# The last layer of a two-layer adaLN transformer kernel moves into the block of the softmax layer and FFN

## The chip, the core and the metric

The kernel runs on one core of a Trainium2 chip. The metric is the device time of one execution in microseconds (us); the median of several runs is compared. The engines are TensorE (PE in the profile, its weight loads PEld), VectorE (DVE), ScalarE (ACT), GpSimd (POOL) and SyncE (SP), which here only issues DMAs.

## The reference

Sixteen elements of 512 tokens by 256 channels go through two layers. Every half layer normalises x, scales and shifts it by its modulation, computes and adds the result times a gate.

```python
h = _layernorm(x) * (1 + ca) + sa
x = x + ga * _L0_attn_ref(h, ...)      # causal softmax attention, 16 heads
h = _layernorm(x) * (1 + cb) + sb
x = x + gb * _L0_ffn_ref(h, ...)       # W1, gelu, W2
...
x = x + ga * _L1_attn_ref(h, ...)      # causal linear attention, features elu + 1
...
# _L1_ffn_ref: h @ (W + up_aux @ (lora_up @ (lora_down @ down_aux))).T + b
x = x + gb * _L1_ffn_ref(h, ...)
```

## The kernel before, in words

The program has three blocks, one after the other: the setup (modulations, the FFN's weights summed from low-rank parts), the softmax layer with the FFN behind it (`softmax_and_ffn_phase`, whose programs end with the methods of class `Ffn`), and the last layer, linear attention and the low-rank linear map (`tail_phase`). A block has one program for each engine, written out by hand in the order in which that engine runs it; engines meet only by semaphores. Tiles of the second block have names with `soft_`, those of the third `lin_`, those that live through both `top_`. At the end of a block's memory (`Memory.__exit__`, lines 63 to 68) stand a barrier of all engines, a clearing of the block's semaphores and a second barrier. SyncE waits ahead of it until all 16 stores of the FFN have landed (line 1859).

Both phases run over the elements with a body per element, and work for the next ones is mixed into it. In `Ffn` a body has 8 steps j: TensorE makes a tile of W1 h (`up_tile`, line 1816), ScalarE its gelu (1795), VectorE splits that into two fp32r parts (1802, 1804), and TensorE adds the W2 product of a tile two steps older (1834). The last of these products go into two banks, which VectorE multiplies with the gate (140); GpSimd adds x (147) and SyncE stores (151). Inside the FFN's last body the last layer's first element is already normalised, transposed and split (`next_norm`), and its weights are split (`next_weights.split_piece`).

The tail runs bodies of 30 slots from a table `PLAN`, which sets the order on TensorE; the other engines' steps are due some slots later. Body -1 holds the first projections: "qk" 0 and 1 (line 1390) make q and k of 128 channels, ScalarE takes Exp (1151), VectorE makes lin_low and then lin_qT or lin_kT (1279, 1288). "v" 0 and 1 (1404) wait until the bank of the projection before is free, that is until VectorE has read it. Between them stand four small products (`whole_weight`, 1448 to 1455), and VectorE adds them to the base weight (1212). TensorE waits for that ahead of the first scores (1334), since they use the same banks. In body -1 VectorE also does parity (1189), the statistics of element 1 (201 to 213) and the bias rows (1199 to 1202), ahead of lin_low; ScalarE normalises element 1 (231) ahead of the first Exp. GpSimd starts the block with constants (1057 to 1075).

Of the kernel before, what the change touches and what calls it, by code (L numbers as in the profile page):

```python
# [8 lines left out]

# [7 lines left out]
ALU = mybir.AluOpType  # L17
# [7 lines left out]
P = 128  # L25
D = 256
# [11 lines left out]
HEADS4 = 4  # L38
NEG = -1e30
# [4 lines left out]
ds = bass.ds  # L44

# [66 lines left out]
class Stream:  # L112


    def __init__(self, m, x_in, x_out, gates, x, gated, gate):
        self.x_in, self.x_out, self.gates, self.n = x_in, x_out, gates, x_in.shape[0]
        self.x, self.gated, self.gate = x, gated, gate
        names = "x_loaded0 x_loaded1 gates_loaded gated_done x_done stored"
# [30 lines left out]
    def store(self, e, b):  # L149
        e.wait_ge(self.s["x_done"], 2 * (b + 1))  # L150
        e.dma_start(self.x_out[ds(b, 1)].rearrange("o p t d -> p (o t) d"),
                    self.x[:, ds(b, 1)].rearrange("p o t d -> p (o t) d")).then_inc(self.s["stored"], 16)
# [12 lines left out]
class Norm:  # L165


    def __init__(self, m, x_in, consts, scale, shift, tiles, name="ln", rows_of=None, stream=None, second=None):
# [12 lines left out]
        for signal in ("x_loaded", "bn_done", "aggregating", "mv_done", "veps_done", "rstd_done", "nmr_done", "normed",  # L181
# [121 lines left out]
def softmax_and_ffn_phase(nc, m, n, x_in, x_mid, x_out, weights, norm, gates, gates1, consts, late, summed, sums_stored,  # L303
                          mods1, tiles, next_weights, next_norm):
# [139 lines left out]

    with nc.Block() as block:

        @block.sync
        def _(e):
# [58 lines left out]
            ffn.sync(e)  # L507

        @block.gpsimd
        def _(e):  # L510
# [60 lines left out]
            ffn.gpsimd(e)  # L571

        @block.scalar
        def _(e):
# [80 lines left out]
            ffn.scalar(e)  # L655

        @block.vector
        def _(e):
# [89 lines left out]
            ffn.vector(e)  # L748

        @block.tensor  # L750
        def _(e):
# [138 lines left out]
            ffn.tensor(e)  # L890

def tail_phase(nc, m, n, x_in, x_out, weights, norm, gates, consts, w_t, bias, low_rank, gates2, mods2):
# [5 lines left out]
    wt = weights.parts  # L900
    qT = m.sb("qT", [P, C, S])
# [3 lines left out]
    vaug = m.sb("vaug", [P, T, C, 2, 4, 32])  # L905
    pT = [m.sb(f"pT{i}", [P, 4, S]) for i in range(2)]
    sums = m.sb("sums", [P, C, CHUNKS, 2, 4, 32])
    own = m.sb("own", [P, CHUNKS, 2, 4, 32])
    parity = m.sb("parity", [P, 2])
    tri = m.sb("tri", [P, P])  # L910
    h = norm.h[0]
    oT = m.sb("oT", [P, 2, S])
    rec = m.sb("rec", [P, T * 4])
    den = m.sb("den", [P, T * 4])
    on = m.sb("on", [P, T, D])
    aT = [m.sb(f"aT_{part}", [P, C, S], F32R) for part in ("hi", "lo")]
    xres = m.sb("xres", [P, T, D])
    gated = m.sb("gated", [P, T, D])
    gate = m.sb("gate", [P, D])
    ex = m.sb("ex", [P, S])  # L920
    low = m.sb("low", [P, 2, S])

    lora_down_t, down_aux, lora_up_t, up_aux_t = low_rank
    rank, dd, ud = lora_down_t.shape[1], lora_down_t.shape[0], lora_up_t.shape[1]
    w = [m.sb(f"wl_{part}", [P, C, D], F32R) for part in ("hi", "lo")]
# [1095 lines left out]
```

## Time and profile before

| | us |
|---|---|
| median of 3 runs (lowest, highest) | 1973.63 (1973.22, 1978.65) |
| the profiled execution | 1977.43 |
| its span, first to last instruction | 1975.6 |

Of the span TensorE is busy 1870.4 us (95%), VectorE 1397.6 (71%), ScalarE 1067.3 (54%) and GpSimd 545.0 (28%). The granted clock of TensorE is 0.975 of full speed in the mean. Full speed, 1.00 in the profile, is 2.4 GHz; the other level, 0.50, is 1.2 GHz. The profiled execution lies 1.83 us above its span and 3.80 us above the median. Matmul ends are modelled, and a busy TensorE is not TensorE at its peak. The idle time that a row gives in brackets is that of the engine right before this instruction, and the arrow names what ended it.

### The profile page before, as it was taken

The numbers are of one execution on the slowest core, as the hardware profiler recorded it, in microseconds if no ns is written. First come the engines' busy times: TensorE is split into PE (matmuls) and PEld (weight loads), VectorE is DVE, ScalarE is ACT, GpSimd is POOL, SyncE is SP. The second block draws the span as 40 slices with busy tenths as digits, with TensorE's granted clock in tenths as the row PEclk, the third lists the DMA queues.
The fourth block names the chain that finished last, engine by engine and source line by source line (L and its number), as shares of the span: only waits on it lengthen the run. The fifth ranks groups of instructions, "written<-read, shape, count | busy, mean of one in ns | idle before, by whom it ended". The sixth has DMA issues, their size and how long they took to land. (4 is left out here: it accounts for less than half of the span.)

```text
span 1975.6 us, 50062 instructions
## 1 busy us (share of the span) xinstructions
PE 1870.4 (95%) x16538; PEld 1514.4 (77%) x16538; DVE 1397.6 (71%) x4193; ACT 1067.3 (54%) x2005; POOL 545.0 (28%) x802
## 2 busy tenths in 40 slices
PE   7988999999999999999899999996999999999995
PEld 5876677677777677776589999995788888888885
DVE  5547788788878787888566666665576767767663
ACT  3534666666666666666533333332566656566662
POOL 0033222222222222223212111112133343433423
PEclk9997999999999999999999999998999999999998
DMA  8955454454544444455231111101211111110101
GB/s 216 239 137 90 91 100 98 95 98 98 99 95 97 95 98 95 97 101 109 76 129 43 53 53 42 42 22 51 68 41 56 36 69 35 57 46 35 58 26 46
DMA packets 72434, 159.61 MB, mean 81 GB/s; under 512 B 17918, under 2 KB 25559, under 8 KB 71767
## 3 DMA queue, kind: packets, MB, share of 16 engines
q1 hardware_dynamic: 70230, 157.35, 33.4%
q8 instruction: 57, 0.93, 0.2%
q10 hardware_dynamic: 2048, 0.53, 0.1%
q14 instruction: 99, 0.80, 0.1%
HBM read 79.62 MB, written 27.33 MB: 54 GB/s over the span
## 5 line engine op out<-in xcount | busy, mean ns | idle before, releaser
L675 DVE CUSTOM_DVE_ANT_0 soft_nat<-soft_nat,soft_neg_mask 128x512 f32<-128x512 f32 (+3 forms) x1024 | 480.3, 515 | 123.4 <-PE soft_nat L766 105.5
L583 ACT ACTIVATE soft_pT<-soft_st 128x512 f32<-128x512 f32 x640 | 375.2, 600 | 295.2 <-PE soft_st L781 282.1
L560 POOL TENSOR_SCALAR_AFFINE_SELECT soft_pT<-soft_pT 128x256 f32<-128x256 f32 (+1 forms) x384 | 177.7, 484 | 581.8 <-ACT soft_pT L583 543.9
L781 PE MATMUL soft_st<-soft_pack 97*128 97x512 f32 (+3 forms) x1024 | 295.9, 351 | 20.2 <-DMA soft_pack<-soft_mrow 9.6
L766 PE MATMUL soft_nat<-soft_pack 96*128 96x512 f32 (+3 forms) x1024 | 284.5, 340 | 9.1 <-DVE soft_mcol L675 4.8
L766 PEld LDWEIGHTS soft_nat<-soft_pack 96*128 96x128 f32 x1024 | 178.0, 194 | 63.3 <-issue 32.5
L781 PEld LDWEIGHTS soft_st<-soft_pack 97*128 97x128 f32 x1024 | 166.1, 191 | 56.2 <-ACT soft_pT L583 29.3
L1795 ACT ACTIVATE soft_g<-soft_st 128x512 f32<-128x512 f32 x128 | 76.3, 597 | 214.3 <-PE soft_st L1816 214.0
L797 PE MATMUL soft_pv<-soft_pT,soft_vaug 128*32 128x512 f32 (+3 forms) x2048 | 169.8, 450 | 1.5 <-ACT soft_oT L598 1.5
L675 DVE DVE_READ_ACCUMULATOR2_ANT soft_mcol<- 128x1 f32 x1024 | 145.4, 142 | 0.0
L1108 POOL TENSOR_SCALAR_AFFINE_SELECT lin_pT<-lin_pT 128x512 f32<-128x512 f32 x128 | 79.0, 638 | 238.4 <-ACT lin_pT L1134 238.2
L797 PEld LDWEIGHTS soft_pv<-soft_pT,soft_vaug 128*32 128x32 f32 x2048 | 54.6, 111 | 103.3 <-issue 97.6
L1802 DVE CAST soft_ffn_g_hi<-soft_g 128x512 fp32r<-128x512 f32 x128 | 58.3, 456 | 103.1 <-ACT soft_g L1795 103.0
L1245 DVE TENSOR_TENSOR lin_pT<-lin_st,lin_tri 128x512 f32<-128x512 f32 x128 | 82.0, 682 | 49.2 <-PE lin_st L1334 49.2
L1834 PE MATMUL soft_nat<-soft_ffn_w_hi,soft_ffn_g_hi 128*128 128x256 f32 x384 | 108.3, 282 | 1.2 <-DVE soft_ffn_w_lo L1787 1.2
L1834 PE MATMUL soft_nat<-soft_ffn_w_hi,soft_ffn_g_lo 128*128 128x256 f32 x384 | 108.4, 282 | 0.0
L1834 PE MATMUL soft_nat<-soft_ffn_w_lo,soft_ffn_g_hi 128*128 128x256 f32 x384 | 108.3, 282 | 0.0
L1804 DVE TENSOR_TENSOR soft_ffn_g_lo<-soft_g,soft_ffn_g_hi 128x512 fp32r<-128x512 f32 x128 | 103.2, 806 | 4.4
L1134 ACT ACTIVATE lin_pT<-lin_st 128x512 f32<-128x512 f32 x128 | 69.7, 599 | 42.2 <-PE lin_st L1334 42.1
L1139 ACT ACTIVATE lin_oT<-lin_pv 128x512 f32<-128x512 f32 x64 | 37.9, 592 | 97.8 <-PE lin_pv L1369 97.8
L217 POOL TENSOR_TENSOR soft_ffn_ln_rstd<-soft_ffn_ln_veps,top_minus_half 128x4 f32<-128x4 f32 x16 | 18.5, 1158 | 230.1 <-DVE soft_ffn_ln_veps L213 230.1
L1834 PEld LDWEIGHTS soft_nat<-soft_ffn_w_hi,soft_ffn_g_hi 128*128 128x128 f32 x384 | 72.9, 190 | 6.8 <-issue 1.4
(260 smaller groups left out, 4504.2 us busy)
## 6 DMA issues: line engine op xcount, KB each, us to landing
soft_pack<-soft_split SPq DMA_DIRECT2D x768, 64.0 KB, 2.4
set_raw<-in_ab SPq DMA_DIRECT2D x64, 320.0 KB, 15.0
top_ln_x<-x_after SPq DMA_DIRECT2D x17, 512.0 KB, 4.1
top_ln_x<-in_x SPq DMA_DIRECT2D x16, 512.0 KB, 3.6
soft_late<-in_x SPq DMA_DIRECT2D x16, 512.0 KB, 3.9
x_after<-soft_late SPq DMA_DIRECT2D x16, 512.0 KB, 2.9
soft_ffn_x<-x_after SPq DMA_DIRECT2D x16, 512.0 KB, 4.0
x_after<-soft_ffn_x SPq DMA_DIRECT2D x16, 512.0 KB, 2.9
```

The costliest lines, as they stand in the source:

```text
L560: e.affine_select(out=part, in_=part, pattern=[[0, part.shape[1]], [1, P]], compare_op=ALU.is_ge, fill=0.0, base=0, channel_multiplier=-1) ...
L583: e.activation(dst, bank[:], ACT.Exp, scale=float(HD) ** -0.5).then_inc(s[f"exp{i}_done"], 1)
L675: mm = e.tensor_tensor_reduce(bank[:, at:at + keys], bank[:, at:at + keys], neg_mask[:, S - keys:S], 1.0, LOWEST, ALU.add, ALU.max, cols[: ...
L766: mm = e.matmul(bank[:, at:at + keys], pack[0:MAX_ROW, 0, hd, P * t:P * t + P], pack[0:MAX_ROW, 1, hd, 0:keys], start=(i == 0), stop=True, ...
L781: mm = e.matmul(bank[:, at:at + S - P * t], pack[0:rows, 1, hd, P * t:P * t + P], pack[0:rows, 0, hd, P * t:S], start=True, stop=True, ski ...
L797: mm = e.matmul(pv[32 * hd:32 * hd + 32, P * j:S], vaug[par][:, j, 4 * G + hd, :], pT[G % 2][:, sl, at:at + S - P * j], start=(j == 0), st ...
L1108: e.affine_select(out=rows, in_=rows, pattern=[[0, T], [1, P]], compare_op=ALU.is_ge, fill=0.0, base=0, channel_multiplier=-1).then_inc(s[ ...
L1134: e.activation(pT[part % 2][:, i, :], st[i][:], ACT.Copy).then_inc(s["copied_act"], 1)
L1245: e.tensor_tensor(pT[part % 2][:, i, :].rearrange("p (t x) -> p t x", t=T), st[i][:].rearrange("p (t x) -> p t x", t=T), tri[:].rearrange( ...
L1795: e.activation(self.g32[:, j % 2, :], self.up[j % 2][:], ACT.Gelu_apprx_tanh).then_inc(s["gelu_done"], 1)
L1804: e.tensor_tensor(g[1][:, r, :], self.g32[:, j % 2, :], g[0][:, r, :].bitcast(F32), ALU.subtract).then_inc(s["g_lo_done"], 1)
L1834: mm = e.matmul(bank[:, t % 2 * D:(t % 2 + 1) * D], self.g[z][:, j % self.RING, t * P:(t + 1) * P], self.w[1][a][:, j, :], start=(i == 0 a ...
```

## The change

The last layer no longer has a block of its own. `tail_phase` returns the programs of the five engines and two more pieces, `loads` and `constants`; the block of softmax layer and FFN runs them behind the FFN's. The barriers, the clearing and SyncE's wait for all stores are gone from between. PSUM: the tail's score banks are `st` 0 and 1 and `nat` 1 and 2 of the older layers, its `gen` 2 is `nat` 0. SBUF: its tiles lie over those of the softmax layer and FFN. Where they lie over the x of the FFN's elements 0 to 12, a program waits until 13 stores have landed; the last three stores count on a semaphore of their own (`stored_last`), for which the first copies of scores and SyncE's body 1 wait. TensorE waits for all gelus and for the gated results of 15 elements, ahead of the first scores for all 16. SyncE issues the small weights and x of element 1, and GpSimd makes the constants, inside the FFN's last body. ScalarE normalises element 1 behind the second Exp. The semaphore `aggregating` is shared between all norms.

The diff without its shifted indentation, cut to its core:

```diff
@@ class Stream, store
+            self.s["stored_last" if isinstance(b, int) and b >= self.n - LAST else "stored"], 16)
@@ main_phase (before: softmax_and_ffn_phase)
+    m.tensors.close()
+    lin = Memory(nc, "lin")
+    tail = ffn.tail = tail_of(lin, ffn, [st[0], st[1], nat[1], nat[2]], pv, [*gen, nat[0]])
...
             ffn.sync(e)
+            tail.sync(e)
...
             ffn.tensor(e)
+            tail.tensor(e)
@@ tail_phase
+    def loads(e):
+        e.wait_ge(ffn.res.s["stored"], 16 * (n - LAST))
+        for dst, src in ((ldt[:], lora_down_t), (da[:], down_aux), (lut[:], lora_up_t), (uat[:], up_aux_t),
+                         (b32[0:1], bias), (b32[LO:LO + 1], bias), (base[:], w_t.rearrange("(c p) n -> p c n", p=P))):
+            e.dma_start(dst, src).then_inc(s["small_loaded"], 16)
...
-                if valid(b + 2, n):
+            if valid(b + 2, n) and not (isinstance(b, int) and b < 0):
                     norm.load(e, b + 2)
-                if isinstance(b, int) and b == -1:
-                    for dst, src in ((ldt[:], lora_down_t), (da[:], down_aux), (lut[:], lora_up_t), (uat[:], up_aux_t),
...
+            if isinstance(b, int) and b == 1:
+                e.wait_ge(ffn.res.s["stored_last"], 16 * LAST)
...
+    def constants(e):
+        e.wait_ge(ffn.res.s["stored"], 16 * (n - LAST))
...
+    def scalar(e):
+        e.wait_ge(ffn.res.s["stored"], 16 * (n - LAST))
...
-                    if slot_ in (18, 19, 20, 21) and valid(b + 2, n):
+                if slot_ in (18, 19, 20, 21) and valid(b + 2, n) and not (isinstance(b, int) and b < 0):
                         norm.normalise(e, b + 2, slot_ - 18)
...
+                            if isinstance(bb, int) and bb == 0 and part == 0:
+                                e.wait_ge(ffn.res.s["stored_last"], 16 * LAST)
...
                             e.activation(ex[:], bank[:], ACT.Exp).then_inc(s["ex_done"], 1)
+                        if isinstance(bb, int) and bb == 0 and part == 1:
+                            for t in range(T):
+                                norm.normalise(e, 1, t)
...
+    def vector(e):
+        e.wait_ge(ffn.res.s["stored"], 16 * (n - LAST))
...
+    def tensor(e):
+        e.wait_ge(ffn.s["gelu_done"], FT * n)
+        e.wait_ge(ffn.res.s["gated_done"], 2 * (n - 1))
...
                         if isinstance(b, int) and (b, part) == (0, 0):
                             e.wait_ge(s["whole_done"], 1)
+                        e.wait_ge(ffn.res.s["gated_done"], 2 * n)
@@ class Ffn, sync and gpsimd
+            if isinstance(b, int) and b == n - 1:
+                self.tail.loads(e)
+                self.next_norm.load(e, 1)
 
         bodies(e, n, body)
-        e.wait_ge(res.s["stored"], 16 * n)
...
+            if isinstance(b, int) and b == n - 1:
+                self.tail.constants(e)
```

The order of three engines at the border, before and after. Names in brackets are semaphores. In the kernel before, the third block's semaphores have the numbers, and so the names, of older ones, such as set_wm_loaded1.

TensorE, from the FFN's last product to the start of the last layer's second projection, before:

```order
L1834 MATMUL soft_pv<-soft_ffn_w_hi,soft_ffn_g_lo 128x256
L445 UNCONDITIONAL_BRANCH
L1325 UNCONDITIONAL_BRANCH [waits barrier_Pool_Activation_PE_DVE_SP_release]
L1390 MATMUL lin_gen<-top_ln_h_hi,top_w_hi 128x512 [waits top_lin_w_split,top_lin_ln_h_lo_done]
L1390 MATMUL lin_gen<-top_ln_h_hi,top_w_hi 128x512
L1390 MATMUL lin_gen<-top_ln_h_hi,top_w_lo 128x512 x2
L1390 MATMUL lin_gen<-top_ln_h_lo,top_w_hi 128x512 x2
L1390 MATMUL lin_gen<-top_ln_h_hi,top_w_hi 128x512 [waits top_lin_ln_h32_done]
```

and after:

```order
L1863 MATMUL soft_pv<-soft_ffn_w_hi,soft_ffn_g_lo 128x256
L1416 MATMUL soft_gen<-top_ln_h_hi,top_w_hi 128x512 [waits top_lin_ln_h_lo_done,top_lin_w_split,soft_ffn_gated_done,soft_ffn_gelu_done]
L1416 MATMUL soft_gen<-top_ln_h_hi,top_w_hi 128x512
L1416 MATMUL soft_gen<-top_ln_h_hi,top_w_lo 128x512 x2
L1416 MATMUL soft_gen<-top_ln_h_lo,top_w_hi 128x512 x2
L1416 MATMUL soft_nat<-top_ln_h_hi,top_w_hi 128x512 [waits top_lin_ln_h32_done]
```

The two branches with the barrier's wait are gone, and the first projection waits for the gelus and the gated results; the order is the same.

ScalarE, from the last gelus to the first lin_km, before:

```order
L1795 ACTIVATE soft_g<-soft_st 128x512 [waits soft_ffn_g_lo_done,soft_ffn_up_ready] x2
L445 UNCONDITIONAL_BRANCH
L1120 UNCONDITIONAL_BRANCH [waits barrier_Pool_Activation_PE_DVE_SP_release]
L231 ACTIVATE top_ln_n<-top_ln_x,top_lin_ln_nmr,top_lin_ln_rstd 128x256 [waits top_lin_ln_hT_ready,top_lin_ln_nmr_done]
L231 ACTIVATE top_ln_n<-top_ln_x,top_lin_ln_nmr,top_lin_ln_rstd 128x256 x3
L1151 ACT_TABLE_LOAD
L1151 ACTIVATE lin_ex<-lin_gen 128x512 [waits set_wm_loaded1]
L1151 ACTIVATE lin_ex<-lin_gen 128x512 [waits set_mods_done,set_wm_loaded1]
L1160 ACTIVATE lin_km<-lin_kT,lin_parity 128x512 [waits soft_ln_h_hi_done,set_gates_ready]
```

and after:

```order
L1824 ACTIVATE soft_g<-soft_st 128x512 [waits soft_ffn_g_lo_done,soft_ffn_up_ready] x2
L1171 ACT_TABLE_LOAD [waits lin_qk_ready]
L1171 ACTIVATE lin_ex<-soft_gen 128x512 [waits soft_ffn_stored]
L1171 ACTIVATE lin_ex<-soft_nat 128x512 [waits lin_low_done,lin_qk_ready]
L237 ACTIVATE top_ln_n<-top_ln_x,top_lin_ln_nmr,top_lin_ln_rstd 128x256 [waits top_lin_ln_hT_ready,top_lin_ln_nmr_done]
L237 ACTIVATE top_ln_n<-top_ln_x,top_lin_ln_nmr,top_lin_ln_rstd 128x256 x3
L1183 ACTIVATE lin_km<-lin_kT,lin_parity 128x512 [waits lin_parity_set,lin_feat_done]
```

The four normalisations of element 1 (top_ln_n) stood ahead of the table load and the two lin_ex and now stand between these and lin_km.

SyncE, around the FFN's last stores, before:

```order
L151 DMA x_after<-soft_ffn_x 128x1024 [waits soft_ffn_x_done] x3
L445 UNCONDITIONAL_BRANCH [waits soft_ffn_stored]
L1026 UNCONDITIONAL_BRANCH [waits barrier_Pool_Activation_PE_DVE_SP_release]
L188 DMA top_ln_x<-x_after 128x1024 [waits top_lin_ln_normed]
L1038 DMA lin_ldt<-in_lora_down_t 100x4
L1038 DMA lin_da<-in_down_aux 100x256
L1038 DMA lin_lut<-in_lora_up_t 4x50
L1038 DMA lin_uat<-in_up_aux_t 50x256
L1038 DMA lin_b<-in_bias 1x256 x2
L1038 DMA lin_base<-in_w_lin 128x2x256
L188 DMA top_ln_x<-x_after 128x1024 [waits top_lin_ln_normed] x2
```

and after:

```order
L155 DMA x_after<-soft_ffn_x 128x1024 [waits soft_ffn_x_done] x2
L1043 DMA lin_ldt<-in_lora_down_t 100x4 [waits soft_ffn_stored]
L1043 DMA lin_da<-in_down_aux 100x256
L1043 DMA lin_lut<-in_lora_up_t 4x50
L1043 DMA lin_uat<-in_up_aux_t 50x256
L1043 DMA lin_b<-in_bias 1x256 x2
L1043 DMA lin_base<-in_w_lin 128x2x256
L194 DMA top_ln_x<-x_after 128x1024 [waits top_lin_ln_normed]
L155 DMA x_after<-soft_ffn_x 128x1024 [waits soft_ffn_x_done]
L194 DMA top_ln_x<-x_after 128x1024 [waits top_lin_ln_normed] x2
```

The seven small loads and one load of top_ln_x now stand ahead of the last store, and the wait for all stores is gone. GpSimd's constants moved in the same way, ahead of its last two additions of the FFN. On VectorE the order is as before.

## Rows read from the trace of the kernel before

**Rows 1.** Timeline: start, us, engine, line, instruction; SyncE's stores of finished elements.

```profile
1548.95 0.37 SPq L1030 DMA_DIRECT2D out<-lin_gated  x1
...
1584.08 0.36 SPq L1030 DMA_DIRECT2D out<-lin_gated  x1
```

**Rows 2.** Timeline, end of the FFN and the barrier; in brackets idle time and releaser.

```profile
1361.20 0.28 PE L1834 MATMUL soft_pv<-soft_ffn_w_hi,soft_ffn_g_lo 128*128 128x256 f32 x1
...
1362.13 0.68 DVE L140 TENSOR_TENSOR soft_oT<-soft_pv,soft_pT 128x512 f32<-128x512 f32 x1
...
1364.80 0.34 SPq L151 DMA_DIRECT2D x_after<-soft_ffn_x  x1
...
1369.28 1.19 PE L1390 MATMUL lin_gen<-top_ln_h_hi,top_w_hi 128*128 128x512 f32 x2 [7.80 <-PEq L67]
```

**Rows 3.** Timeline, all engines, the last layer's first 14 us.

```profile
1369.09 0.74 POOL L1057 MEMSET lin_own<- 128x768 f32 x1 [4.32 <-POOLq L67]
...
1371.56 0.40 SPq L1038 DMA_DIRECT2D lin_base<-in_w_lin  x1
...
1373.46 0.42 DVE L1189 TENSOR_REDUCE lin_parity<-lin_own 128x2 f32<-128x256 f32 x1 [10.65 <-POOL lin_own L1066]
...
1375.11 0.44 POOL L1075 MEMSET lin_pick<- 1x128 f32 x2
...
1376.77 0.68 DVE L1202 TENSOR_TENSOR lin_bias_rows<-lin_b,lin_b_hi 1x512 fp32r<-1x512 f32 x1
...
1377.55 2.07 ACT L231 ACTIVATE top_ln_n<-top_ln_x,top_lin_ln_nmr,top_lin_ln_rstd 128x256 f32<-128x256 f32 x4 [19.74 <-POOL top_lin_ln_nmr L219]
1379.64 1.28 ACT L1151 ACT_TABLE_LOAD   x1
...
1381.57 0.43 DVE L1279 TENSOR_SCALAR lin_low<-lin_ex 128x512 f32<-128x512 f32 x1 [4.11 <-ACT lin_ex L1151]
...
1382.77 0.80 PE L1404 MATMUL lin_gen<-top_w_hi,top_ln_h_hi 128*128 128x256 f32 x2 [7.76 <-DVE lin_qT L1288]
```

**Rows 4.** Windows: stretch, length, busy (count) of PE, PEld, DVE, ACT, POOL, PEclk, DMA share, GB/s.

```profile
1369.30:1373.30 4.00, 4.00 (x10) 3.13 (x11) 0.00 (x0) 0.00 (x0) 3.52 (x9) 0.50 0.69 191
1375.00:1382.80 7.80, 0.04 (x2) 0.03 (x1) 3.39 (x13) 4.55 (x7) 1.74 (x5) 0.61 0.20 67
1382.80:1390.40 7.60, 7.60 (x28) 6.28 (x29) 1.68 (x4) 2.53 (x4) 0.00 (x0) 0.50 0.01 2
1390.40:1421.40 31.00, 26.76 (x408) 21.73 (x407) 19.49 (x44) 16.50 (x30) 7.07 (x10) 1.00 0.31 99
```

**Rows 5.** Timeline, up to the first scores.

```profile
1385.63 1.09 PE L1451 MATMUL lin_st<-lin_t,lin_lut 4*50 4x256 f32 x2
...
1389.51 1.57 PE L1455 MATMUL lin_st<-lin_uat,lin_t 50*128 50x256 f32 x4
...
1391.12 0.69 DVE L1212 TENSOR_TENSOR lin_whole<-lin_st,lin_base 128x512 f32<-128x512 f32 x1 [3.94 <-PE lin_st L1455]
...
1391.87 1.17 PE L1334 MATMUL lin_st<-lin_qT,lin_km 32*128 32x128 f32 x32 [0.31 <-DVE lin_whole L1212]
```

**Rows 6.** Timeline, a value projection of element 1, and what follows it.

```profile
1416.26 0.40 PE L1404 MATMUL lin_gen<-top_w_hi,top_ln_h_hi 128*128 128x256 f32 x2
...
1417.79 1.08 PE L1360 MATMUL lin_pv<-lin_pT,lin_vaug 128*32 128x128 f32 x32
```

**Rows 7.** Timeline and windows, TensorE in the drain.

```profile
1949.64 0.47 PE L1418 MATMUL lin_gen<-lin_bias_rows,lin_pick 128*128 128x512 f32 x1 [2.47 <-DVE lin_ln_h_lo L257]
...
1950.00:1952.00 2.00, 2.00 (x12) 2.00 (x11) 0.00 (x0) 0.00 (x0) 0.00 (x0) 0.56 0.00 0
```

**Rows 8.** Timeline and windows, FFN's last element.

```profile
1341.87 2.73 POOL L147 TENSOR_TENSOR soft_ffn_x<-soft_ffn_x,soft_oT 128x512 f32<-128x512 f32 x2 [2.72 <-DVE soft_oT L140]
...
1343.49 1.67 DVE L1804 TENSOR_TENSOR soft_ffn_g_lo<-soft_g,soft_ffn_g_hi 128x512 fp32r<-128x512 f32 x1
...
1346.14 0.69 DVE L1804 TENSOR_TENSOR soft_ffn_g_lo<-soft_g,soft_ffn_g_hi 128x512 fp32r<-128x512 f32 x1
...
1344.70:1357.80 13.10, 13.10 (x89) 12.00 (x88) 9.19 (x19) 4.42 (x7) 0.00 (x0) 1.00 0.10 41
```

More of the change, by code:

```diff
@@ L38 @@
 HEADS4 = 4
+LAST = 3
 NEG = -1e30
@@ L44 @@
 ds = bass.ds
+Programs = namedtuple("Programs", "sync gpsimd scalar vector tensor loads constants")
 def since(e, sem, n):
@@ L1478, in _ @@
-            elements(e, n, body, FIRST, n - 2)
+                mm.then_inc(s["v_ready"], 1)
+            if what == "hT2":
+                norm2.transpose(e, bb, part, bank)
+            if what == "out":
+                if part == 0:
+                    e.wait_ge(norm2.s["h_lo_done"], C * (bb + 1))
+                    if isinstance(bb, int) and bb == 0:
+                        e.wait_ge(s["wl_split"], 1)
+                        e.wait_ge(s["bias_split"], 2)
+                        e.wait_ge(s["picked"], 2)
+                e.matmul(bank[:], pick[:], bias_rows[:].rearrange("p r d -> p (r d)"), start=True, stop=False,
+                         skip_group_check=True)
+                for t in (2 * part, 2 * part + 1):
+                    for a, z in PASSES:
+                        for kc in range(C):
+                            mm = e.matmul(bank[:, t % 2 * D:(t % 2 + 1) * D], h2[z][:, kc, t * P:(t + 1) * P], w[a][:, kc, :],
+                                          start=False, stop=(a, z, kc) == (*PASSES[-1], C - 1), skip_group_check=True)
+                mm.then_inc(s["out_ready"], 1)
@@ new lines, in body @@
+        def body(b):
+            for j, (at, what, part, off, bank) in enumerate(plan_of(b)):
+                if not valid(b + off, n) or (what == "hT" and isinstance(b, int) and b == -1):
+                    continue
+                if bank is not None:
+                    bank_free(e, j, b)
+                if what == "scores":
+                    if isinstance(b, int) and (b, part) == (0, 0):
+                        e.wait_ge(s["whole_done"], 1)
+                        e.wait_ge(ffn.res.s["gated_done"], 2 * n)
+                    scores(b, part)
+                elif what == "values":
+                    values(b, part)
+                    before(b, part)
+                elif what == "kv":
+                    states(b + off, part, gen[bank])
+                else:
+                    shared(what, part, b + off, gen[bank])
+                if isinstance(b, int) and b == -1:
+                    whole_weight(what, part)
@@ L1481, in setup_phase @@
+        elements(e, n, body, FIRST, n - 2)
+    return Programs(sync, gpsimd, scalar, vector, tensor, loads, constants)
 def setup_phase(nc, m, n, c_in, wmod_in, logits_in, consts, mods, gates, ab, late, summed, sums_stored, weights, norm):
```

841 lines of the change are left out of this document (401 added, 440 removed).

## The prediction

> **What bounds the kernel now.** I read the layer's own period first, then the timeline around the border of the two blocks, then the clock in the windows view. Inside the last layer TensorE sets the pace: one element's output is stored 35.13 us after the one before, 1584.08 against 1548.95 [rows 1]. Nothing in the change touches that, so the question is only what lies around the border. There the reader is to see two dips. In the first, TensorE ends the FFN at 1361.48 (1361.20 plus 0.28) and starts again at 1369.28, after 7.80 us in which it waited for the barrier's release; the last store of the FFN was issued at 1364.80 and the block waited for it to land [rows 2]. In the second, after its first two projections, it stands until 1382.77, 7.76 us, on VectorE's lin_qT [rows 3]. Behind either dip it runs at half clock: 0.50 in 1369.3 to 1373.3 and in 1382.8 to 1390.4, 1.00 after that [rows 4]. The first scores of the layer (line 1334) start at 1391.87 [rows 5]. From there the layer runs by its own period, so I take **the start of the first scores** as the mark: what it moves, the end moves.
>
> **Part 1, the barrier.** The first projection needs lin's weights and the normalised element 0, both made inside the FFN. Without block end and clearing, TensorE goes on at 1361.48 in place of 1369.28: 7.80 us. This is not yet a gain, since the mark hangs on VectorE.
>
> **Part 2, VectorE's chain.** The order of VectorE is unchanged: FFN's last product, parity, the statistics of element 1, the bias rows, then lin_low and lin_qT. The product ends at 1362.81 (1362.13 plus 0.68) [rows 2]. Before, parity waited 10.65 us for ScalarE's and GpSimd's constants of the new block, which GpSimd only began at 1369.09 [rows 3]. Now they are made inside the FFN's last element, and x of element 1 is loaded there too. So the chain starts at 1362.81. Its body took 1373.46 to 1377.45 without a wait, 3.99 us [rows 3]: done at 1366.80.
>
> **Part 3, ScalarE.** The diff moves element 1's four normalisations from ahead of the first Exp to behind the second. Before, they began at 1377.55 and delayed the table load to 1379.64 and lin_low to 1381.57 [rows 3]. Now the load waits for the first projection: even with six products at half clock (two issue in 0.85 us there, so 2.6 in all, my estimate from row 1369.28) it is ready at 1364.1, plus 1.28 for the table and 0.65 from its end to lin_low (1380.92 to 1381.57) gives 1366.0 [rows 2, 3]. VectorE comes to lin_low only at 1366.80, so both are covered, by 0.8 us; if that cover were gone, each us more would cost one. The moved normalisations, 2.07 us, now stand between the second Exp and lin_km. They end near 1370.0, lin_km 1.4 us later, before the mark: nothing. They also release the load of element 2's x, 9.6 us earlier than before (their end was at 1379.62, now near 1370.0), and its reader stands behind the second scores: nothing.
>
> **Sum to the mark.** From the start of lin_low, 1381.57, to TensorE's first value projection, 1382.77, it was 1.20 us [rows 3], so that projection starts at 1368.00. From there to the mark before: 1391.87 - 1382.77 = 9.10 us, nearly all at half clock [rows 3 to 5]. At half clock again the mark is at 1377.1, a gain of **14.8**. At full clock: a value projection takes 1.53 us (1416.26 to 1417.79) [rows 6] and not 2.86 (1382.77 to 1385.63), twice; the two small weight products, 1.0 and 1.5 us at half clock, I put at 0.6 and 0.9; VectorE's sum behind them takes 0.75 (1391.12 to 1391.87) [rows 5]. That is 5.3 us, the mark at 1373.3, a gain of **18.6**.
>
> Which clock? TensorE works until about 1364.7 and then stands for some 3.3 us on VectorE. The nearest rows are in the drain at the end: it stood 2.47 us ahead of 1949.64, after dense work, and the clock was 0.56 in the 2 us from 1950 [rows 7]. So I expect it to fall here too. Behind the dip of 7.80 us the low clock lasted until about 1373.3, 4 us of work [rows 2, 4]. With 4 us at half clock, the first value projection and the first small product are slow and the rest is fast: 1368.0 + 3.9 + 3.2 = 1375.1, a gain of 16.8. I take this.
>
> The Trainium skill has a rule here, "TensorE: Matmul & The Clock Gate", section "HAM oscillation": waits between bursts send the array back to 1.2 GHz and the next burst starts cold. By that rule, the trace agrees, it gives the middle case and not the 18.6.
>
> **Part 4, what is moved into the FFN's last element.** SyncE issues seven small loads and x of element 1 behind store 14, at about 1345, some 0.4 us each, as the last of the seven shows at 1371.56 [rows 3]; store 15 stands behind them, but it is due only at 1364.80. Nothing. The first copies of scores now wait for store 15; it lands before 1369, the mark is at 1375. Nothing. GpSimd's constants take 6.46 us of it (1369.09 to 1375.55) [rows 3], from about 1344.7, 11 us before its next work. They can disturb VectorE: while GpSimd added at 1341.87, the split at 1343.49 took 1.67 us, where its like at 1346.14 took 0.69 [rows 8]. Four such subtractions lie under the constants. If all four are slowed by 0.98 and four casts by 0.17, that is 4.6 us; VectorE is busy 9.19 of the 13.1 us to 1357.8 [rows 8], so it can take up 3.9 us, and at most 0.7 us reaches the end of the FFN. At best it costs nothing. I take 0.3, nearer to nothing since each row of the constants is short.
>
> The Trainium skill, "SBUF — State Buffer", section "Who interferes with whom", says that a two-input VectorE instruction collides with a GpSimd instruction that reads, not with one that only writes. By this rule the memsets are harmless and only the selects can disturb. VectorE's waits alone would then hide them, and the cost would be 0. The memset half is shown by no row here.
>
> **Sum.** 16.8 - 0.3 = 16.5 us. On the profiled execution's own 1977.43 us that gives 1960.9. The median of the three runs is 1973.63, 3.8 below the profiled one; the border is the same in both, so I take off the same: **1957.1**.
>
> **Rivals.**
> A, the clock doesn't fall in the wait of 3.3 us. For it: in the stretch 1390.4 to 1421.4 TensorE is busy 26.76 of 31 us and the clock stays at 1.00 [rows 4]. Against: the wait of 2.47 us [rows 7]. Gain 18.6, time 1955.0.
> B, the clock stays low up to the mark, as in 1382.8 to 1390.4 [rows 4], and the constants cost their 0.7. Gain 14.1, time 1959.5.
> C, the change doesn't do what it says: one of the new waits (store 15, the small loads, the constants) holds VectorE or TensorE as the barrier did, and only one dip goes. Then the gain is the 7.8 of the barrier, time 1965.8. Against: all of them are due at least 5 us ahead of use.
> D, **slower**: the tiles stand elsewhere. The four score banks are now two of one kind and two of another, and all tiles of the layer have other addresses. If a product with lin_tri out of such a bank, one of 128 on VectorE, or its ScalarE twin, took longer, the element's period would grow. From 0.13 us each, 16.5 / 128, the gain is gone; at 0.2 us the kernel is 9 us slower, 1982.7. Against it: the same banks serve softmax and FFN at the usual rates, and the tiles' shapes are the same.
> E, more goes than I see, as when the first element also fills faster: gain about 21, time 1952.6.
>
> **How the numbers follow.** Middle case 0.52, A 0.17, B 0.15, C 0.07, D 0.04, E 0.05. The range from 1953.5 to 1961.5 takes in the middle case, A and B with 1.5 us for the drain, whose own low clock can fall otherwise [rows 7]: 0.84. What a measurement can tell from no change is 0.3%, 5.9 us. Faster by more: the middle, A, B, C and E, 0.96. Within: half of D, 0.02. Slower: 0.02.
>
> **What would show it.** Right: no TensorE wait at the border; one wait of 3 to 3.5 us on lin_qT right behind the second projection; the mark 16 to 17 us earlier; half clock for about 4 us behind that wait; stores still 35.1 us apart. Part 4 is wrong if the last product of the FFN ends later than before by more than 0.7 us. Part 3 is wrong if lin_low waits for ScalarE. A shows as clock 1.00 throughout, B as 0.50 up to the mark, C as a wait on a load or a store, D as a longer mean of the products with lin_tri. The forecast fails if something that I took as off the path, as the table load, comes last.

## The result, and the profile after

| | before | after |
|---|---|---|
| median, us | 1976.74 of 6 (1973.22 to 1982.38) | 1961.29 of 6 (1957.91 to 1966.74) |
| ratio, 95% interval | | 0.9926 (0.9913 to 0.9939) |
| profiled execution, us | 1977.43, span 1975.6 | 1957.91, span 1956.1 |

The ratio is a gain of 14.6 us, between 12.1 and 17.2. The forecast was a gain of 16.5 and 1957.1 us. The gain lies in the interval; the time came out 4.2 us above the forecast, close to the range's end of 1961.5, and 0.9926 of 1976.74, which is 1962.1, lies past it.

The border of the profiled execution, timeline of the kernel after (start, us, engine, line, instruction, idle time before it and its releaser). It answers to [rows 2, 3, 5]:

```profile
1357.78 0.28 PE L1863 MATMUL soft_pv<-soft_ffn_w_hi,soft_ffn_g_lo 128*128 128x256 f32 x1
1357.96 0.70 PE L1416 MATMUL soft_gen<-top_ln_h_hi,top_w_hi 128*128 128x512 f32 x2
...
1358.71 0.68 DVE L144 TENSOR_TENSOR soft_oT<-soft_pv,soft_pT 128x512 f32<-128x512 f32 x1
...
1359.30 0.41 DVE L1212 TENSOR_REDUCE lin_parity<-lin_own 128x2 f32<-128x256 f32 x1
...
1360.96 0.60 ACT L1171 ACTIVATE lin_ex<-soft_gen 128x512 f32<-128x512 f32 x1
...
1361.52 0.35 SPq L155 DMA_DIRECT2D x_after<-soft_ffn_x  x1
...
1363.33 0.43 DVE L1303 TENSOR_SCALAR lin_low<-lin_ex 128x512 f32<-128x512 f32 x1
...
1364.34 2.07 ACT L237 ACTIVATE top_ln_n<-top_ln_x,top_lin_ln_nmr,top_lin_ln_rstd 128x256 f32<-128x256 f32 x4
...
1364.54 0.50 PE L1430 MATMUL soft_gen<-top_w_hi,top_ln_h_hi 128*128 128x256 f32 x2 [3.04 <-DVE lin_qT L1312]
...
1369.50 0.69 DVE L1235 TENSOR_TENSOR lin_whole<-soft_st,lin_base 128x512 f32<-128x512 f32 x1 [2.27 <-PE soft_st L1481]
...
1370.25 0.38 PE L1360 MATMUL soft_st<-lin_qT,lin_km 32*128 32x128 f32 x2 [0.31 <-DVE lin_whole L1235]
```

TensorE goes on at once. It stands 3.04 us on lin_qT, and 0.31 on lin_whole as before. VectorE's chain starts behind the last product without a wait; lin_low starts 1.77 us after the Exp has ended, so ScalarE is off the path; the normalisations stand behind the second Exp. From the FFN's last product to the first scores it is 12.47 us here (1357.78 to 1370.25) and was 30.67 (1361.20 to 1391.87): 18.2 less. The clock didn't fall, windows of the same execution (columns as in [rows 4]):

```profile
1361.40:1364.50 3.10, 0.09 (x1) 0.00 (x0) 2.91 (x11) 0.81 (x3) 1.47 (x3) 1.00 0.41 169
1364.50:1367.50 3.00, 2.96 (x20) 2.44 (x21) 1.74 (x4) 3.00 (x6) 0.00 (x0) 1.00 0.14 19
```

The rest of the 19.5 us between the two spans lies outside the border. The FFN's last product starts 3.4 us earlier, and that difference is there already in the setup, at SyncE's store of the summed weights: 130.59 in the timeline of before, 126.97 in that of after, here one row of each. It isn't the change's: in a second execution of the changed kernel this store starts at 130.94.

```profile
130.59 0.33 SPq L1560 DMA_DIRECT2D summed<-soft_late  x1
```

```profile
126.97 0.33 SPq L1589 DMA_DIRECT2D summed<-soft_late  x1
```

And the drain took 2.3 us more, whether by the change or not is taken up further down: from the store of element 13 to the end of the span 42.59 before (1975.6 - 1933.01) and 44.94 after (1956.1 - 1911.16). One row of before, then the same place after, timeline and windows:

```profile
1933.01 0.35 SPq L1030 DMA_DIRECT2D out<-lin_gated  x1
```

```profile
1911.16 0.35 SPq L1048 DMA_DIRECT2D out<-lin_gated  x1
...
1918.00:1924.00 6.00, 4.58 (x22) 3.88 (x23) 2.55 (x5) 3.46 (x6) 0.00 (x0) 0.62 0.00 0
```

Nearly 7 us of half clock begin there (0.62 over these 6 us, 0.72 over the next 4), where before ran at 1.00 until the stretch of [rows 7]. In between nothing changed: the period of [rows 1] is 35.11, and the products with lin_tri out of the banks st take 684 ns in the mean (page of after, part 5; those out of nat 681; 682 for all before), and their ScalarE twins 603 and 598 (599 before), so rival D is out.

```profile
1527.30 0.37 SPq L1048 DMA_DIRECT2D out<-lin_gated  x1
...
1562.41 0.36 SPq L1048 DMA_DIRECT2D out<-lin_gated  x1
```

```profile
L1269 DVE TENSOR_TENSOR lin_pT<-soft_st,lin_tri 128x512 f32<-128x512 f32 x64 | 43.8, 684 | 49.0 <-PE soft_nat L1360 49.0
```

### The profile page after: what moved, and what is told of

It is laid out like the page before. It is cut to its first block and busy times, and to the rows that moved or that the text cites. A ratio compares the mean times of both kernels' runs of the same rounds, so it can differ in the third digit from the quotient of the medians.

```text
span 1956.1 us, 50030 instructions
## 1 busy us (share of the span) xinstructions
PE 1863.3 (95%) x16538; PEld 1509.2 (77%) x16538; DVE 1399.0 (72%) x4193; ACT 1068.2 (55%) x2005; POOL 547.8 (28%) x802
## 5 line engine op out<-in xcount | busy, mean ns | idle before, releaser
L795 PE MATMUL soft_st<-soft_pack 97*128 97x512 f32 (+3 forms) x1024 | 296.3, 351 | 19.8 <-DMA soft_pack<-soft_mrow 9.2
L1159 ACT ACTIVATE lin_oT<-soft_pv 128x512 f32<-128x512 f32 x64 | 38.0, 594 | 97.7 <-PE soft_pv L1395 97.7
L223 POOL TENSOR_TENSOR soft_ffn_ln_rstd<-soft_ffn_ln_veps,top_minus_half 128x4 f32<-128x4 f32 x16 | 18.6, 1160 | 230.1 <-DVE soft_ffn_ln_veps L219 230.1
L1269 DVE TENSOR_TENSOR lin_pT<-soft_st,lin_tri 128x512 f32<-128x512 f32 x64 | 43.8, 684 | 49.0 <-PE soft_nat L1360 49.0
L1863 PEld LDWEIGHTS soft_nat<-soft_ffn_w_lo,soft_ffn_g_hi 128*128 128x128 f32 x384 | 73.2, 191 | 5.2
```

Source lines behind the costliest of these rows:

```text
L795: mm = e.matmul(bank[:, at:at + S - P * t], pack[0:rows, 1, hd, P * t:P * t + P], pack[0:rows, 0, hd, P * t:S], start=True, stop=True, ski ...
L1269: e.tensor_tensor(pT[part % 2][:, i, :].rearrange("p (t x) -> p t x", t=T), st[i][:].rearrange("p (t x) -> p t x", t=T), tri[:].rearrange( ...
L1863: mm = e.matmul(bank[:, t % 2 * D:(t % 2 + 1) * D], self.g[z][:, j % self.RING, t * P:(t + 1) * P], self.w[1][a][:, j, :], start=(i == 0 a ...
```

## The experiments

One measure serves all of them, since it leaves out setup and drain: the **stretch** from the start of the FFN's last product to the store of the last layer's element 0. Both starts are read from the timeline of each kernel's profiled execution. The ratio is that of the timed executions to those of the kernel before in the same set; two rows have the profiled execution alone.

```
kernel                     last product  store of el. 0  stretch   wait(s) of TensorE     median us (n)  ratio (95%)
before                     1361.20       1478.64         117.44    7.80, 7.76
before, again              1357.75       1475.13         117.38    7.81, 7.94
before, ScalarE alone      1360.19       1476.43         116.24    7.80, 3.64             1973.14 (12)   0.9989 (0.9975 to 1.0003)
after                      1357.78       1457.00          99.22    3.04                   1961.29 (6)    0.9926 (0.9913 to 0.9939)
after, again               1359.56       1461.74         102.18    3.05                   1959.69 (4)    0.9914 (0.9899 to 0.9928)
after, a third time        1362.02       1465.45         103.43    3.05                   1965.97 (6)    0.9947 (0.9926 to 0.9967)
selects three times        1360.06       1463.49         103.43    2.80
constants back             1362.42       1474.37         111.95    9.56                   1967.61 (12)   0.9965 (0.9948 to 0.9981)
ScalarE back               1360.76       1465.71         104.95    7.21                   1966.09 (6)    0.9947 (0.9932 to 0.9961)
loads back                 1360.79       1470.59         109.80    6.07, 5.73             1971.41 (9)    0.9975 (0.9965 to 0.9985)
store waited for           1355.56       1460.52         104.96    6.06, 0.46             1963.36 (5)    0.9935 (0.9922 to 0.9948)
reordered                  1358.07       1455.56          97.49    1.31                   1955.88 (5)    0.9908 (0.9893 to 0.9923)
reordered, again           1362.39       1459.90          97.51    1.31                   1958.51 (5)    0.9904 (0.9888 to 0.9920)
reordered, weight earlier  1360.76       1457.19          96.43    0.54                   1956.27 (6)    0.9906 (0.9891 to 0.9922)
```

### The changed kernel again, twice

No edit. Expected:

> The changed kernel again, nothing edited. It asks what the first profile can't tell: whether the full clock behind TensorE's wait of 3.04 us at the border was the rule or luck, and where the gap between the gain of the profiled runs (19.5 us of span) and that of the timed runs (ratio 0.9926, some 14.6 us) lies. Theory 1: the clock stays at 1.00 behind a wait of 3 us, so from the FFN's last product to the first scores it is 12.5 us again, and the level of a run is made in the setup and the drain, which differ from run to run (start of the FFN's last product anywhere between 1357 and 1363, end of the span 44 to 45 us after the last store but one). Theory 2, the forecast's middle case: the clock falls in such a wait in some executions, and the stretch is then 14.3 to 16.5 us. Time near 1961, ratio to before 0.991 to 0.994 by both.

> The changed kernel a third time. Its two profiles so far have the same wait of 3.04 and 3.05 us at the border and differ in the clock behind it: 1.00 throughout and a stretch of 12.47 us from the FFN's last product to the first scores, or 0.50 for some 7 us and 15.46. Theory 1: a wait of this length is on the edge, so a third profile shows one of these two values (within 0.3) and nothing between; gain at the border 18.2 or 15.2. Theory 2: the clock comes back at any time, and a value between them appears. The time stays at 0.991 to 0.993 of before.

Measured: the same wait and another clock. Timeline of the second execution, then its windows:

```profile
1359.56 0.28 PE L1863 MATMUL soft_pv<-soft_ffn_w_hi,soft_ffn_g_lo 128*128 128x256 f32 x1
...
1366.31 0.58 PE L1430 MATMUL soft_gen<-top_w_hi,top_ln_h_hi 128*128 128x256 f32 x2 [3.05 <-DVE lin_qT L1312]
...
1375.02 0.38 PE L1360 MATMUL soft_st<-lin_qT,lin_km 32*128 32x128 f32 x2 [0.30 <-DVE lin_whole L1235]
```

```profile
1363.20:1366.30 3.10, 0.06 (x1) 0.00 (x0) 2.90 (x10) 0.81 (x3) 1.44 (x3) 1.00 0.41 169
1366.60:1373.20 6.60, 6.60 (x27) 5.38 (x27) 1.42 (x3) 3.55 (x8) 0.00 (x0) 0.50 0.23 82
```

Windows of the third:

```profile
1368.80:1371.00 2.20, 2.20 (x13) 1.80 (x14) 1.26 (x3) 2.20 (x5) 0.00 (x0) 0.79 0.03 7
1371.00:1380.00 9.00, 9.00 (x55) 6.66 (x54) 1.53 (x3) 2.90 (x6) 0.00 (x0) 0.50 0.17 58
```

Windows of the kernel whose selects are done three times, which is told of below:

```profile
1364.00:1366.80 2.80, 0.01 (x1) 0.00 (x0) 2.64 (x8) 0.77 (x3) 1.38 (x2) 1.00 0.45 187
1366.80:1370.00 3.20, 3.19 (x16) 2.18 (x17) 1.64 (x4) 3.20 (x7) 0.00 (x0) 0.72 0.13 26
1370.00:1375.20 5.20, 5.20 (x19) 3.86 (x18) 0.76 (x2) 0.99 (x2) 0.00 (x0) 0.50 0.22 88
```

Up to the first scores the second took 15.46 and the third 15.30, which is one of the two values asked about. But in the third the half clock lasts until 1380, past the first scores at 1377.32, and costs 1.4 us more behind them (88.13 from there to the store of element 0, 86.72 in the second): theory 2 of the third execution holds there. The kernel whose selects are done three times has the same order at the border and a wait of 2.80. With it there are four executions: clock 1.00 throughout in one, half clock for 7 to 10 us in three. In none of the three did the clock fall inside the wait: it was 1.00 over all of it and fell behind the start of the first value projection, by 0.3 us in the second execution and by 1.3 and 1.4 us in the other two. Against 117.4 the stretch is 18.2, 15.2, 14.0 and 14.0 shorter, 15.3 in the mean. The gain of the timed executions differs between the sets too: 14.6 us, 17.0 and 10.5 (ratios 0.9926, 0.9914 and 0.9947).

### One part undone at a time

```
constants back    -  if b == n - 1: self.tail.constants(e)     (FFN, GpSimd)
                  +  constants(e)  ahead of the last layer's elements on GpSimd
ScalarE back      -  normalise(1, t) behind the Exp of part 1
                  +  normalise(1, t) ahead of the Exp of part 0
loads back        -  tail.loads(e); next_norm.load(e, 1)       (FFN, SyncE)
                  +  loads(e); norm.load(e, 1)  behind the FFN's last store
store waited for  +  e.wait_ge(ffn.res.s["stored_last"], 16 * LAST)
                     first in the last layer's tensor, vector and scalar programs
```

> One part undone: GpSimd makes the constants of the last layer at the start of its own program there, behind its add of the FFN's last element, and not inside the FFN's last element. In the changed kernel the add starts at 1358.95 and takes 2.55, so the constants start at 1361.5, and in the kernel before parity followed their start by 4.4 us (1369.09 to 1373.46). Theory 1 (VectorE's chain is the path, term by term): parity at 1365.9 in place of 1359.30, 6.6 later, TensorE's wait grows from 3.04 to 9.6, the clock falls as it did behind 7.80, and the stretch from the first value projection to the first scores takes 9.1 in place of 5.7: 10 us slower than the changed kernel, so a gain of 5 of the 15 is left. Rival (constants were hidden anyway, only the barrier counted): within 1 us of the changed kernel. It also tells what the constants cost inside the FFN: if they disturb VectorE there, the FFN ends up to 0.7 earlier here.

> One part undone: ScalarE normalises element 1 ahead of the first Exp again. It needs rstd and nmr of GpSimd, done at 1363.36 in the changed kernel; four normalisations 2.07, table load 1.28, Exp 0.65: lin_low at 1367.4 in place of 1363.33, 4.1 later. Theory 1: TensorE waits 7.1 us and the clock falls behind it (it did behind 7.80), 3.4 more: 7.5 slower. Rival A (the clock doesn't fall here whatever the wait): 4.1 slower. Rival B (off the path, as the table load was before): within 1 us.

> One part undone: the seven small loads and x of element 1 are issued by SyncE behind the FFN's last store and not ahead of it. The store is issued at 1361.52 in the changed kernel; eight issues of some 0.4 us put x of element 1 at 1364.7 and its landing near 1367 (estimate). Theory 1: VectorE's statistics start near 1367 in place of 1359.63, some 7.4 later, TensorE waits twice (on the small loads for the first weight product, then on lin_qT), and the low clock of a long wait comes on top: the stretch from the FFN's last product to the first scores takes 20 to 23 us in place of 12.5 to 15.5, so 6 to 8 slower than the changed kernel. Rival: the loads were off the path, within 1 us.

> The barrier's core put back alone: TensorE, VectorE and ScalarE each wait for the landing of the FFN's last store before their work on the last layer; constants and loads stay early and nothing is cleared. The store is issued at 1361.52 and lands about 2 us later (estimate). Theory 1: all start at 1363.6 in place of TensorE's 1357.96 and VectorE's 1359.30; VectorE's chain is the path, so the loss is 4.3 us and not the 5.6 of TensorE, with up to 3 more by the clock: stretch to the first scores 16.8 to 19.8. Theory 2 (what counts is TensorE's own stop, as the 7.80 before): 5.6 and more, and TensorE's second wait shrinks below 3.05.

**Constants back**: the wait is the one expected. Timeline of that kernel:

```profile
1370.44 0.42 DVE L1213 TENSOR_REDUCE lin_parity<-lin_own 128x2 f32<-128x256 f32 x1 [6.42 <-POOL lin_own L1082]
...
1375.68 0.80 PE L1431 MATMUL soft_gen<-top_w_hi,top_ln_h_hi 128*128 128x256 f32 x2 [9.56 <-DVE lin_qT L1313]
```

The stretch is 8.5 longer than the longest of the changed kernel (103.43), 12.7 longer than the shortest, and the median is 7.9 us above that of the changed kernel in the same set (1959.69). The constants are a large part of the gain.

**ScalarE back**: TensorE waits 7.21 us. Timeline of that kernel, then its windows:

```profile
1371.64 0.80 PE L1430 MATMUL soft_gen<-top_w_hi,top_ln_h_hi 128*128 128x256 f32 x2 [7.21 <-DVE lin_qT L1312]
```

```profile
1364.40:1371.60 7.20, 0.03 (x1) 0.00 (x0) 2.88 (x10) 4.55 (x7) 1.42 (x3) 0.78 0.39 146
1371.60:1373.60 2.00, 1.96 (x9) 1.96 (x10) 1.33 (x3) 0.60 (x1) 0.00 (x0) 0.50 0.03 8
```

The clock falls inside that wait (0.78 over it) and comes back 3.6 us behind it, so only part of the low clock lies under work. The stretch is 1.5 to 5.7 us longer than the changed kernel's three; against the first of them, from which the expectation was worked out, the 5.7 lies between the 7.5 of theory 1 and the 4.1 of rival A.

**Loads back**: two waits, the first on the landing of lin_base. Timeline:

```profile
1367.69 0.47 SPq L194 DMA_DIRECT2D top_ln_x<-x_after  x1
1370.04 1.02 PE L1476 MATMUL soft_st<-lin_da,lin_ldt 100*4 100x256 f32 x2 [6.07 <-DMA lin_base<-in_w_lin]
1371.86 1.41 DVE L207 BATCH_NORM_STATS2 top_lin_ln_stats<-top_ln_x 128x6 f32<-128x256 f32 x4 [9.15 <-DMA top_ln_x<-x_after]
```

The issue of x is 3.2 us behind the store's at 1364.51, as estimated, but VectorE can use it only 4.2 us later (1371.86), nearly twice what I had put. 23.0 us to the first scores (1360.79 to 1383.82), the upper end of what was expected. Which of the two is dearer isn't settled: the stretch says the constants (111.95 against 109.80), the ratio the loads (0.9975 against 0.9965), and the intervals of the two ratios overlap. The constants' stretch is that of one of their kernel's slower executions, 1975.17 against a median of 1967.61.

**Store waited for**: the barrier's core alone costs less than constants or loads.

```profile
1361.90 1.22 PE L1419 MATMUL soft_gen<-top_ln_h_hi,top_w_hi 128*128 128x512 f32 x2 [6.06 <-DMA x_after<-soft_ffn_x]
...
1368.07 0.50 PE L1433 MATMUL soft_gen<-top_w_hi,top_ln_h_hi 128*128 128x256 f32 x2 [0.46 <-DVE lin_qT L1314]
```

TensorE's second wait shrinks to 0.46: the projections run at half clock and come late themselves, as theory 2 said, while the total of 18.2 to the first scores lies within theory 1's 16.8 to 19.8. In return the half clock is spent on the projections, and from the first value projection to the scores it is 5.71 at full clock. The stretch is 1.5 to 5.7 longer than the changed kernel's three. By time it is some 2 us (1963.36 against 1961.3, the median of all 16 executions of the changed kernel), which these few executions don't tell from none: the ratio 0.9935 lies within the changed kernel's own 0.9914 to 0.9947. Dropping the barrier is needed to move the loads and constants across it.

### ScalarE's move alone, in the kernel before

```
+  if b == 0 and part == 1:  normalise(1, t) for t in 0..3, behind the Exp
-  normalise(b + 2, ...) in body -1
```

> One part alone, on the kernel before: ScalarE normalises element 1 behind the second Exp; barrier, loads and constants as before. In the kernel before VectorE was done with the bias rows at 1377.45 and waited until 1381.57 for the Exp behind the normalisations. Theory 1: lin_low at 1377.5, 4.1 earlier, TensorE's wait 7.76 shrinks to 3.6; the first scores 4.1 earlier, or more if the clock comes back sooner: 4 to 7 us faster than before. Rival (as the kernel before has other late things, such as lin_base's landing or the weight products): under 1 us.

TensorE's wait is 3.64, as worked out, and the first scores come 3.6 earlier (27.11 us behind the last product, 30.67 before). But the whole stretch is only 1.2 shorter; the windows of that kernel say where the rest went:

```profile
1377.70:1392.00 14.30, 14.29 (x71) 10.79 (x71) 3.70 (x7) 5.76 (x11) 1.23 (x2) 0.50 0.12 38
```

14.3 us at half clock, where before it was 7.6 [rows 4]. Most of what the shorter wait gave, the low clock took, in this execution. The gain of 0.0011 has an interval of -0.6 to 4.9 us: not told from none.

### GpSimd beside the FFN's last element

```
-  for t in range(CHUNKS):
+  for again, t in [(again, t) for again in range(3) for t in range(CHUNKS)]:    (six selects each)
```

> The changed kernel with the six selects of the constants done three times over inside the FFN's last element (same values): 8.4 us more of GpSimd's work beside VectorE's splits, up to 1357.7, ahead of its add at 1358.95. In the changed kernel VectorE's casts beside the constants took 0.66 to 0.68 in place of 0.43, its subtractions 0.80 in place of 0.69, and from the statistics of element 0 to the FFN's last product it was 25.74 us, as before the change. Theory 1 (VectorE's waits for TensorE take it up): 25.74 again, with more casts at 0.67. Theory 2 (the cover is thin, as the forecast's bound of 0.7 us for four slowed subtractions): 26.0 to 27.

The timeline of the changed kernel has GpSimd's constants, then VectorE beside them; its windows show that TensorE didn't wait:

```profile
1342.44 4.22 POOL L1082 TENSOR_SCALAR_AFFINE_SELECT lin_own<-lin_own 128x256 f32<-128x256 f32 x6
1346.72 1.11 POOL L1086 MEMSET lin_vaug<- 128x1024 f32 x1
1347.78 0.53 POOL L1087 MEMSET lin_bias_rows<- 128x512 f32 x1
1348.25 0.48 POOL L1088 MEMSET lin_pick<- 128x128 f32 x1
...
1345.56 0.79 DVE L1833 TENSOR_TENSOR soft_ffn_g_lo<-soft_g,soft_ffn_g_hi 128x512 fp32r<-128x512 f32 x1
1346.28 0.66 DVE L299 CAST top_w_hi<-soft_late 128x512 fp32r<-128x512 f32 x1
1346.98 0.69 DVE L302 TENSOR_TENSOR top_w_lo<-soft_late,top_w_hi 128x512 fp32r<-128x512 f32 x1
1347.90 0.68 DVE L1831 CAST soft_ffn_g_hi<-soft_g 128x512 fp32r<-128x512 f32 x1 [0.23 <-ACT soft_g L1824]
```

```profile
1344.70:1357.80 13.10, 13.10 (x96) 12.30 (x94) 10.64 (x21) 3.60 (x6) 4.22 (x8) 1.00 0.19 64
```

TensorE is busy 13.10 of 13.10 us. From VectorE's statistics of element 0 to the last product it is 25.74 us before, after, and with the selects three times over (12.19 us of them): theory 1. A subtraction beside selects takes 0.79 or 0.80 in place of 0.69, not the 1.67 that it takes beside GpSimd's add [rows 8].

### The kernel before again

> The kernel before again, for what is fixed in it and what isn't. Theory 1: its waits at the border are 7.80 and 7.76 again and the stretch from the FFN's last product to the first scores is 30.7 within 0.5; the FFN's last product starts 1 to 5 us away from 1361.20, since setup and softmax layer differ between executions. Theory 2: the low clock behind its waits lasts longer or shorter (as in the kernel before with the normalisations moved, where it lasted past the first scores), and the stretch comes out 1 us or more away from 30.67.

7.81 and 7.94, stretch 117.38 against 117.44, last product 3.45 us earlier: theory 1. In two executions the border of the kernel before is the same to 0.1 us; what varies is around it.

### Beyond the change: a shorter wait

```
 vector, body -1:   -  statistics(1), variance(1) in slots 10 to 14;  bias rows in slot 20
                    +  all_statistics(1) in slot 28, behind lin_kT;  bias rows in body 0, slot 7
 scalar:            -  normalise(1, t) behind the second Exp
                    +  normalise(1, slot_ - 2) in slots 2 to 5 of body 0
```

> A step beyond the change: VectorE's statistics of element 1 (2.2 us) go behind the second key product, the three bias rows (1.5 us) into the body of element 0, and ScalarE's four normalisations of element 1 into the body of element 0. In the changed kernel lin_low starts at 1363.33 while Exp has ended at 1361.56 and parity at 1359.7. Theory 1: lin_low at 1361.6, TensorE's wait 3.04 shrinks to 1.3, the first scores 1.7 us earlier, the whole kernel 1.7 faster. Rival (something is late next: the statistics now hold lin_t, the small weight products or lin_km): below 0.5 us, with a TensorE wait ahead of line 1481's product or the scores.

> The reordered kernel (statistics, bias rows and normalisations of element 1 behind the first features) again, beside the changed one on the same chip. Theory 1: with its wait of 1.31 us the clock never falls at the border, so the stretch is 10.8 again, and over many executions the kernel is faster than the changed one by 1.7 plus about half of the 3.0 that the low clock costs that one in some of them: 2 to 4 us. Rival: the clock can fall behind 1.31 us too, stretch near 13 to 14, and the difference to the changed kernel is under 2 us.

lin_low follows the Exp at once, and TensorE waits 1.31 us in both executions. One row of the first:

```profile
1363.11 0.50 PE L1432 MATMUL soft_gen<-top_w_hi,top_ln_h_hi 128*128 128x256 f32 x2 [1.31 <-DVE lin_qT L1314]
```

The clock is 1.00 behind it both times, and the stretch 97.49 and 97.51. That is 1.7 less than the changed kernel at its shortest and 5.9 less than at its longest. Over all timed executions the medians are 1955.9 (10) and 1961.3 (16), 5.4 apart, where 2 to 4 was expected.

The further step moves the three small weight products one place earlier, the second of them into the wait:

```
 tensor:  t1 behind qk 0 (was qk 1);  t2 behind qk 1 (was v 0);  w behind v 0 (was v 1);  copies and sum likewise
```

> The reordered kernel (statistics, bias rows and normalisations of element 1 behind the first features), and further the three steps of the low-rank weight each one place earlier: its first product behind the first projection, its second behind the second projection, in TensorE's wait, its third behind the first value projection, and its sum ahead of the first scores' turn. In the reordered kernel the stretch from the FFN's last product to the first scores took 10.76, of it 1.31 a wait and 0.31 on the sum lin_whole. Theory 1: one product of 0.5 goes into the wait and the 0.75 of the sum is covered: 9.6 us, 1.2 less than that kernel, and some 4 to 6 less than the changed one. Rival (the sum or lin_km comes late, or the copies hold lin_low up): 10.8 or more.

The wait is 0.54, 9.67 us to the first scores as worked out, and the sum lin_whole is no longer waited for. The stretch is 1.1 less than that of the reordered kernel; the times (0.9906 against 0.9908 and 0.9904) can't tell the two apart. Both kernels have medians below the changed kernel's in every set (1955.88, 1958.51 and 1956.27; the changed one's lowest is 1959.69).

## Why the forecast held and where it failed

**Part 1 held**, with the limit that it names: the 7.80 us of the barrier were no gain by themselves. The run that only waits for the store shows it: a wait of 6.06 us on TensorE made the stretch 1.5 to 5.7 longer.

**Part 2 held.** From the start of the last product on VectorE to lin_low it is 4.62 after (1358.71 to 1363.33) where the working has 4.67 (0.68 and 3.99). Constants back and loads back show that both moves were needed. The row of parity's wait of 10.65 us names only GpSimd's lin_own [rows 3], not ScalarE.

**Part 3 held**, lin_low doesn't wait for ScalarE; its cover was 1.8 us and not 0.8, since the projections ran at full clock.

**Part 4** put the constants' disturbance at 0.3: it is 0.0. The bound of 0.98 for a subtraction was taken from a row beside GpSimd's add, and beside selects it is 0.11. The Trainium skill, "SBUF — State Buffer", section "Who interferes with whom", tells two-input instructions beside a reading GpSimd instruction (0.80 beside selects) from those beside memsets (0.69): this trace agrees. It also has casts among the instructions that can run in a two-port mode, which contends with GpSimd, and here one took 0.68 in place of 0.43 beside memsets alone (1347.90), which the forecast's "the memsets are harmless" had left out.

**Sum to the mark, the step that failed in its mechanism: "With 4 us at half clock".** The wait came out as worked out (3.04, forecast 3.3), and so did the two ends, 5.71 us from the first value projection to the first scores at full clock (estimated 5.3) and 8.71 at half clock (9.10 before). But the middle case, the likeliest on record, is in none of four executions. Either the clock doesn't fall, rival A with its 18.6 (18.2 measured), or it stays low for 7 to 10 us, up to or past the mark, rival B with its 14.1 (14.8 without the constants' 0.7; 15.2, 14.0 and 14.0 measured). The rows of before had both lengths, 4 us of low clock behind the wait of 7.80 and 7.6 behind that of 7.76 [rows 4], and the forecast took the shorter without a reason. The mean, 15.3, is within 1.5 of the 16.8 only because the two sides average out: that is luck. The Trainium skill, "TensorE: Matmul & The Clock Gate", section "HAM oscillation", has the next burst of products start at 1.2 GHz behind a wait that throttles. Here it began at full clock in all four executions, and in three the clock fell 0.3 to 1.4 us later.

**The sum left the drain out.** In the four executions it took 44.94, 43.45, 43.49 and 43.55 us, 43.86 in the mean, against 42.59 and 42.66 before: 1.2 lost. With 0.3 gained by the period (0.02 each for 13 elements), 15.3 - 1.2 + 0.3 = 14.4 us, near the 14.6 of the ratio. That the change costs something in the drain isn't shown: over the other kernels it took 41.81 to 44.99 us, and 43.99 in the kernel before with ScalarE's move alone.

**Sum, the step that failed in the time: "The median of the three runs is 1973.63, 3.8 below the profiled one ... I take off the same".** Three executions don't fix the level: the medians of before in the four sets are 1976.7, 1976.1, 1976.2 and 1975.9, so that of the first three was 2.5 low, by chance. The range had 1.5 us for the drain, which from B's 1959.5 makes 1961.0 and not its 1961.5, and nothing for the level. From the profiled execution's own 1977.43 the same sum gave 1960.9, against 1961.29. The 4.2 us of error are 3.1 of level (1976.74 - 1973.63) and 1.1 of gain (16.5 against the 15.45 between the two medians).

Rival C is out: no row of the border names a new semaphore as what ended a long wait. E's 21 us are reached only by the reordered kernel with the weight earlier (117.4 less 96.4).

## What to carry to other kernels

When a barrier goes, count what arrives last behind it, not the barrier's own wait: here putting a wait for the last store back cost some 2 us, while leaving the constants or the loads behind it cost 8 to 10, both by the medians. When a wait of TensorE is shortened, work out the gain for both clocks: behind 2.80 to 3.05 us the clock fell in three executions of four, and behind the 1.31 and 0.54 us that were left once 3.7 us of VectorE's work had moved behind the first features it held in three of three. So few executions don't show the shorter wait to be the cause. Give the level of a forecast the scatter that single executions show (9 us in the first six of the kernel before, 13 over all its sets), and state the gain apart from it.

## What was not expected of the hardware

- The same program with the same wait of 3.04 to 3.05 us kept clock 1.00 once and fell to 0.50 twice, and a near twin with 2.80 us fell too. Each time the fall came behind the wait: in the third execution 1.00 over the wait, and 0.79 over the 2.2 us of dense work after it.
- The length of low clock doesn't follow the length of the wait. Behind 3.64 us it was 14.3 us of work, behind 7.76 it was 7.6, behind 7.21 it was 3.6.
- The drain shows it too. The changed kernel's second execution and the reordered one have the same waits there (1.10, 0.83, 0.59, 2.77 us), and at the same distance from the store of element 13 (16 to 22 and 16 to 24 us behind it) the clock is 0.72 in the one and 1.00 in the other. Windows, one row of each:

```profile
1931.80:1937.80 6.00, 5.03 (x26) 4.75 (x26) 2.55 (x10) 0.03 (x1) 0.00 (x0) 0.72 0.00 1
```

```profile
1925.60:1933.60 8.00, 3.58 (x26) 3.31 (x26) 3.25 (x11) 1.59 (x4) 2.84 (x4) 1.00 0.00 1
```

The drain takes 43.45 us in the one and 41.81 in the other. What decides whether the clock falls stays open: no run here set it.
